# Batches joined by data alone in a convolution, attention and expert kernel

## The chip, the cores and the metric

The kernel runs on one core of one Trainium2 chip. The metric is the device time of one execution in microseconds (us), lower is better. A core has TensorE (PE in the profile, its weight loads are PEld), VectorE (DVE), ScalarE (ACT), GpSimd (POOL) and SyncE (SP), which here only issues transfers. Each engine works through its own instruction queue in order; a q behind its name means the engine's sequencer, which handles waits, branches and the issue of transfers. Engines wait for each other by semaphores.

## What is computed

The input is four images of 64 x 64 pixels with 128 channels in fp32. For each image:

```
c1 = conv3x3(elu(x), W1) + b1
a, b = split(conv3x3(c1, W2) + b2)
c3 = a * sigmoid(b)
q, k, v = c3 @ Wq + bq, c3 @ Wk + bk, c3 @ Wv + bv      # 4, 4, 16 columns
atten = softmax of q k^T / 4 below the diagonal, times v
t = x + c3 + tile(atten, 8) @ W3 + b3
t = t + attention of 4 heads over all 4096 tokens (layernorm(t))
t = t + best 2 of 8 experts, weighted by the router (layernorm(t))
```

## The kernel before

One image is one batch; a batch goes through these stages, each in chunks of 512 tokens (J = 8 chunks). Each engine has one loop over the first three batches and a copy of the loop's body for the last.

- **Conv 1** (`x_to_channels`, `elu_min`, `elu_exp`, `elu`, `conv1`, `keep_conv1`): TensorE transposes a chunk of x, VectorE and ScalarE form the elu into the padded image `c0`, TensorE sums nine taps, ScalarE stores the sum, GpSimd transforms it to `c1v` (lines 530 to 533). For batch 0 it stands ahead of the loop; for the others it runs among the expert stage of the batch before.
- **Conv 2** (`conv2`, line 1366): 24 matmuls of 128x256 for a chunk, in four quarters of six. After each quarter, ScalarE (`keep_gate` line 676, `keep_a` line 681, `tanh` line 687) and VectorE (`quarter`, lines 894 to 905) take the sums out; the third quarter of a chunk (`n % QUARTER == 0 and q >= 2`) waits until VectorE has used the first, by the semaphore conv2_part_used. Chunks 0 and 1 stand at the start of a batch, then `project0` (line 1346) multiplies queries and keys of chunk 0, `high0` (ScalarE, line 668) and `split0` (VectorE) put their high and low parts into the tables `q0` and `k0`. Only some rows of these tables are written there: the others must be 0, and row 32 of `k0` must be 1.
- **First attention** over pairs of chunks (lines 1391 to 1446), then its result and the residual go to `xt`, whose last chunk is ready with the semaphore t0_stored.
- **Layernorm and projection** (`norm` line 1011, `normalise` line 1021, `to_channels` line 1507, `keys`, `queries`, `values`): VectorE normalises tiles of 128 tokens, TensorE transposes and multiplies them. SyncE copies parts of the keys to the 96 rows of `kst` (line 480, 48 transfers) and of the queries to those of `qst` (line 468, 12 transfers a chunk). A row 96 of 1s in `kst` and of 0s in `qst` joins them; GpSimd writes it (lines 600 to 605) once the buffers that share its memory are read.
- **Second attention** (lines 1557, 1567, 1577, exponentials by ScalarE at line 777, sums by VectorE at line 1149): about 576 us of a batch's 1100.
- **Experts** (line 1740, ScalarE line 832, VectorE lines 1281 and 1284): TensorE's results of a token tile go to VectorE and ScalarE, GpSimd adds ScalarE's share (lines 621, 625), `finish` (lines 1260, 1262) ends a chunk and SyncE sends it out (line 490).

Between batches all five engines meet: at its end each adds 1 to the semaphore batch_done (ENGINES = 5) and at the top of the loop waits until it holds five more. SyncE adds its 1 only after the last output has landed. Right behind the meeting GpSimd runs `clear_tables`: it sets `q0`, `k0` and the free columns of `v0` (lines 559 to 566), and then adds b3 to x (line 584). VectorE waits for the tables ahead of its first `quarter`.

At the start SyncE waits until GpSimd has zeroed four buffers, issues 39 transfers of constants and weights, and then the input in four quarters, W1 and W2. TensorE, ScalarE and VectorE wait until all weights have landed and three small preparations on VectorE (lines 855 to 861) are done.

## Time and profile before

| | |
|---|---|
| median of 3 runs | 4457.59 us (4456.52 to 4459.7) |
| the profiled execution | 4457.09 us, span 4455.3 us |
| busy, share of the span | PE 91%, DVE 75%, ACT 60%, POOL 11% |
| start to the end of conv 1 of batch 0 | 105.7 us |
| start of conv 2 of batches 0 to 3 | 109.4, 1214.0, 2316.4, 3409.5 us |

The profile lists instructions with start and length, and behind an instruction, in brackets, how long its engine had been idle and which instruction released it. A release through batch_done or through a table is shown with the sequencer that added last (POOLq, SPq). The granted clock (PEclk) is a share of TensorE's full 2.4 GHz; 0.50 is the lower level of 1.2 GHz.

### The profile page before, as it was taken

What the parts mean: (1) busy time and instruction counts of PE and PEld (TensorE: products, weight loads), DVE (VectorE), ACT (ScalarE), POOL (GpSimd) and SP (SyncE); (2) the same over time, 40 slices, a digit from 0 to 9 for tenths busy, and PEclk for the clock granted to TensorE, in tenths of its full rate; (3) what the DMA queues carried; (4) which work ended last, traced back from release to release, by engine and by line L of the source; (5) the groups of instructions that cost most, each with busy time, mean ns of one, the idle gap of its engine ahead of it and who ended that gap; (6) DMA issues with size and microseconds to landing.
All of it is one profiled execution on the core that took longest, in us unless ns stands there. A gap on an engine that the chain in (4) does not pass through costs nothing. (4 is left out here: it accounts for less than half of the span.)

```text
span 4455.3 us, 63310 instructions
## 1 busy us (share of the span) xinstructions
PE 4070.0 (91%) x21088; PEld 2032.1 (46%) x21088; DVE 3321.4 (75%) x4120; ACT 2657.6 (60%) x3325; POOL 469.5 (11%) x424
## 2 busy tenths in 40 slices
PE   6897999998899799999889969999988997999987
PEld 3663444444465344444446534444445643444434
DVE  1475899995557589999556759999945666999986
ACT  1134788883313388888232448888813244888873
POOL 2102000001410200000240020000024002000002
PEclk9899999998989999999899989999989998999998
DMA  1002000001000200000100020000010002000000
GB/s 51 1 1 51 21 15 8 15 8 36 20 1 1 64 8 15 14 10 8 36 20 1 1 64 15 8 15 8 8 35 20 1 1 64 15 8 15 15 2 19
DMA packets 75908, 80.40 MB, mean 18 GB/s; under 512 B 12816, under 2 KB 57008, under 8 KB 75568
## 3 DMA queue, kind: packets, MB, share of 16 engines
q1 hardware_dynamic: 75568, 76.07, 6.9%
q8 instruction: 189, 3.10, 0.3%
q14 instruction: 151, 1.24, 0.1%
HBM read 17.30 MB, written 8.39 MB: 6 GB/s over the span
## 5 line engine op out<-in xcount | busy, mean ns | idle before, releaser
L777 ACT ACTIVATE prob<-ps 128x1024 f32<-128x1024 f32 x2048 | 1943.6, 1033 | 355.0 <-PE ps L1557 349.8
L1149 DVE TENSOR_TENSOR psums<-psums,prob 128x2048 f32<-128x2048 f32 x704 | 1605.7, 2281 | 27.5 <-ACT prob L777 1.9
L1557 PE MATMUL ps<-qst,kst 97*128 97x512 f32 x4096 | 1201.1, 423 | 28.6 <-DMA qst<-hi 21.6
L1557 PEld LDWEIGHTS ps<-qst,kst 97*128 97x128 f32 x4096 | 705.7, 190 | 796.4 <-ACT prob L777 636.2
L1567 PE MATMUL ps<-prob,v 128*32 128x512 f32 x8192 | 1018.1, 601 | 0.0
L1145 DVE TENSOR_TENSOR psums<-prob 128x2048 f32<-128x2048 f32 x160 | 366.4, 2290 | 178.0 <-ACT prob L777 178.0
L715 ACT ACTIVATE prob<-ps 128x1024 f32<-128x1024 f32 x288 | 288.7, 1022 | 346.9 <-PE ps L1413 346.9
L1366 PE MATMUL ps<-c1v,w 128*128 128x256 f32 x1536 | 436.3, 408 | 50.2 <-SPq L494 28.5
L1567 PEld LDWEIGHTS ps<-prob,v 128*32 128x32 f32 x8192 | 198.1, 109 | 454.9 <-issue 344.4
L1366 PEld LDWEIGHTS ps<-c1v,w 128*128 128x128 f32 x1536 | 307.8, 205 | 127.7 <-issue 55.5
L942 DVE TENSOR_REDUCE mx<-ps 128x1 f32<-128x512 f32 x448 | 298.5, 689 | 82.9 <-PE ps L1391 81.4
L1391 PE MATMUL ps<-k,q 128*128 128x512 f32 (+2 forms) x576 | 288.7, 510 | 38.7 <-DVE mx L942 22.7
L1324 PE MATMUL ps<-c,w 128*128 128x512 f32 x576 | 273.3, 628 | 14.8 <-DMA w<-in_L_conv_W 7.9
L1740 PE MATMUL ps<-ew,xhT 128*128 128x512 f32 x512 | 229.1, 601 | 0.0
L1413 PE MATMUL ps<-q,k 128*128 128x512 f32 x576 | 201.6, 442 | 16.2 <-ACT prob L715 16.2
L832 ACT ACTIVATE prob<-ps,psums 128x128 f32<-128x128 f32 x512 | 145.9, 368 | 114.2 <-PE ps L1740 114.2
L512 POOL MEMSET c<- 128x66 f32 x4 | 0.6, 160 | 1818.8 <-DVE xt L1167 1818.8
L1324 PEld LDWEIGHTS ps<-c,w 128*128 128x128 f32 x576 | 112.8, 202 | 146.5 <-issue 136.4
L1577 PE MATMUL ps<-psums,ones 128*32 128x512 f32 x1280 | 167.4, 595 | 7.6 <-DVE psums L1149 7.6
L1426 PE MATMUL ps<-prob,v 128*32 128x512 f32 x1152 | 159.5, 627 | 9.6 <-POOL prob L593 9.6
L1391 PEld LDWEIGHTS ps<-k,q 128*128 128x128 f32 x576 | 107.5, 190 | 129.6 <-DVE mx L942 87.7
L621 POOL TENSOR_TENSOR prob<-prob 128x1024 f32<-128x1024 f32 x32 | 75.3, 2353 | 805.3 <-ACT prob L832 805.3
(171 smaller groups left out, 2996.3 us busy)
## 6 DMA issues: line engine op xcount, KB each, us to landing
kst<-prob SPq DMA_DIRECT2D x192, 128.0 KB, 2.4
qst<-hi SPq DMA_DIRECT2D x256, 64.0 KB, 2.0
prob<-in_x SPq DMA_DIRECT2D x16, 512.0 KB, 6.8
qst<-lo SPq DMA_DIRECT2D x128, 64.0 KB, 2.0
out<-work SPq DMA_DIRECT2D x32, 256.0 KB, 2.3
w<-in_L_conv_W SPq DMA_DIRECT2D x12, 384.0 KB, 6.2
w<-in_L_conv_W SPq DMA_DIRECT2D x4, 576.0 KB, 7.7
ew<-in_L_ffn_expert_w SPq DMA_DIRECT2D x1, 512.0 KB
```

What stands on the lines that cost most here:

```text
L715: act.activation(prob[:, n % RING, 0:2, :], ps[:, bank:bank + 2, :], ACT.Exp, scale=0.25).then_inc(s_e0, 1)
L777: act.activation(prob[:, kt % RING, 2 * h2:2 * h2 + 2, :], ps[:, bank:bank + 2, :], ACT.Exp, scale=float(P) ** -0.5).then_inc(s_e1, 1)
L942: ins = dve.tensor_reduce(mx[:, qt, c:c + 1], ps[:, m % 2, :], AX_X, ALU.max)
L1145: dve.tensor_tensor(group, prob[:, (kt - 1) % RING, :, :], prob[:, kt % RING, :, :], ALU.add).then_inc(s_sum, 1)
L1149: dve.tensor_tensor(group, group, prob[:, kt % RING, :, :], ALU.add).then_inc(s_sum, 1)
L1324: last = mm(ps[:, sum_bank1(j), :], w1[:, k, :], inner(c0, j, k // 3, k % 3), start=(k == 0), stop=(k == 8))
L1366: last = mm(ps[:, conv_bank(j) + q % 2, at:at + PART], w2[:, part, ky, P * half:P * half + P], c1v[:, part, r:r + ROWS, :], start=(ky == 0 ...
L1391: mm(ps[:, k % 2, 0:w], q0[:, j, P * qt:P * qt + P], k0[:, c, 0:w], start=True, stop=True).then_inc(s_ms, 1)
L1413: last = mm(ps[:, pair_bank0(n) + k, :], k0[:, kt // CT, P * (kt % CT):P * (kt % CT) + P], q0[:, j, :], start=True, stop=True)
L1557: last = mm(ps[:, bank + i, :], kst[0:97, h, P * kt:P * kt + P], qst[0:97, c % 2, h, :], start=True, stop=True)
L1567: last = mm(ps[D * h:D * h + D, 6, :], v1[:, kt, D * h:D * h + D], prob[:, kt % RING, h, :], start=(kt == 0), stop=(kt == T - 1))
L1740: last = mm(ps[:, 2 * (t % 3) + half, :], xhT[:, P * t:P * t + P], ew[:, 4 * half:4 * half + 4, :], start=True, stop=True)
```

## The change

The meeting goes: each engine waits only for what it needs. `q0` and `k0` are set by four ScalarE instructions of 128x2048 that stand between the first steps of a batch; a new column pair of the constants (C_ROW) gives their bias, 1 in row 32 for `k0`. GpSimd clears only columns of `v0`. Row 96 of `kst` and `qst` comes by five transfers from row 32 (1s) and row 33 (0s) of `k0`. At the start SyncE first issues constants, b1, the first quarter of x, W1, the rest of x and W2, and only then waits for the zeroed buffers and issues the 33 smaller transfers and the expert weights; the preparations on VectorE stand behind its elus of batch 0, and TensorE and ScalarE wait for constants and b1 alone (s_w0) until conv 1 of batch 0 is done. `high0` uses another quarter of `work` (1 in place of 2), since quarters 2 and 3 may still be on their way out; ScalarE waits for the outputs only ahead of the second attention (s_sent).

```diff
@@ sync
-            sp.wait_ge(s_zero, 4)
-            for dst, src in weight_loads:
-                sp.dma_start(dst, src).then_inc(s_w, 16)
...
             def batch(b, last):
-                sp.wait_ge(s_batch, b * ENGINES + ENGINES)
-                sp.sem_inc(s_none, 1)
+                sp.wait_ge(s_table, b * 4 + 4)
+                sp.wait_ge(s_conv2, 4 * (b * J + J))
+                for h in range(H - 1):
+                    sp.dma_start(kst[96:97, h, :].bitcast(F32),
+                                 k0[32:33, :, :].bitcast(F32).rearrange("p j n -> p (j n)")).then_inc(s_row, 16)
+                sp.wait_ge(s_t0s, b * J + J)
+                sp.dma_start(kst[96:97, H - 1, :].bitcast(F32),
+                             k0[32:33, :, :].bitcast(F32).rearrange("p j n -> p (j n)")).then_inc(s_row, 16)
+                sp.dma_start(qst[96:97, :, :, :].bitcast(F32).rearrange("p u h n -> p (u h n)"),
+                             k0[33:34, :, :].bitcast(F32).rearrange("p j n -> p (j n)")).then_inc(s_row, 16)
...
-                sp.sem_inc(s_batch, 1)
-
-            load_batch(0)
-            sp.sem_inc(s_batch, 1)
+                sp.sem_inc(s_sent, 1)
+
+            sp.dma_start(con[:, :], consts).then_inc(s_w0, 16)
+            sp.dma_start(b1[:, :], a["L0_conv_b1"].rearrange("(c o) -> c o", o=1)).then_inc(s_w0, 16)
+            load_x(0, 0)
+            load_w1()
+            for q in range(1, 4):
+                load_x(0, q)
+            load_w2()
+            sp.wait_ge(s_zero, 4)
+            for dst, src in weight_loads:
+                sp.dma_start(dst, src).then_inc(s_w, 16)
+            sp.sem_inc(s_sent, 1)
@@ gpsimd
-            def clear_tables(b):
-
-                pool.memset(q0[:, :, :].bitcast(F32), 0.0).then_inc(s_table, 1)
-                pool.memset(k0[:, :, :].bitcast(F32), 0.0).then_inc(s_table, 1)
+            def clear_values():
+
                 pool.memset(v0[:, :, DV + 1:32], 0.0)
...
-                pool.memset(k0[32:33, :, :].bitcast(F32), 1.0).then_inc(s_table, 1)
...
-                pool.memset(kst[96:97, 0:3, :].bitcast(F32), 1.0)
-
-                pool.wait_ge(s_t0s, b * J + J)
-                pool.sem_inc(s_none, 1)
-                pool.memset(qst[96:97, :, :, :].bitcast(F32), 0.0)
-                pool.memset(kst[96:97, 3, :].bitcast(F32), 1.0).then_inc(s_bp, 1)
@@ scalar
+                def set_table(dst, first, one_in_row):
+
+                    act.activation(dst[:, first:first + J // 2, :].rearrange("p j n -> p (j n)"),
+                                   ones32[:, 0:1].broadcast_to([P, HALF]), ACT.Identity,
+                                   bias=con[:, C_ROW + one_in_row:C_ROW + one_in_row + 1],
+                                   scale=0.0).then_inc(s_table, 1)
...
                 act.wait_ge(s_q1, b * J + 1)
+                act.wait_ge(s_row, b * 80 + 80)
...
+                act.wait_ge(s_sent, b + 1)
                 for c in range(J):
                     chunk(c)
...
-                act.wait_ge(s_ys, b * T + T)
-                act.sem_inc(s_batch, 1)
@@ vector
-                dve.wait_ge(s_table, b * 5 + 5)
                 for j in range(2):
                     for q in range(4):
                         quarter(j, q)
+                dve.wait_ge(s_table, b * 4 + 4)
+                dve.wait_ge(s_v0set, b + 1)
                 split0(0)
@@ tensor
-            pe.wait_ge(s_prep, PREP)
+            pe.wait_ge(s_w0, 32)
...
-                pe.wait_ge(s_batch, b * ENGINES + ENGINES)
-                pe.sem_inc(s_none, 1)
...
-                pe.wait_ge(s_bp, b * 2 + 1)
+                pe.wait_ge(s_row, b * 80 + 80)
...
-                pe.wait_ge(s_y, b * T + T)
-                pe.sem_inc(s_batch, 1)
+                pe.wait_ge(s_yu, b * T + T)
+                pe.wait_ge(s_ys, b * T + T)
+                pe.wait_ge(s_ebu, b * J + J)
```

On TensorE, at the end of the loop's body before: the last expert matmuls, the branch back to the loop's top, and behind it the body of the last batch, which starts with conv 2 (ew are expert weights, c1v the transformed image).

```order
L1740 MATMUL ps<-ew,xhT 128x512 [waits last_experts_scaled,first_experts_used]
L1740 MATMUL ps<-ew,xhT 128x512
L1746 REGISTER_ALU [waits expert_multiplied]
L1746 COMPARE_AND_BRANCH
L1366 MATMUL ps<-c1v,w 128x256 [waits batch_done,conv1_transformed,conv2_weights_transformed]
```

The same place after the change.

```order
L1734 MATMUL ps<-ew,xhT 128x512 [waits last_experts_scaled,first_experts_used]
L1734 MATMUL ps<-ew,xhT 128x512
L1741 REGISTER_ALU [waits expert_bias_used,last_experts_scaled,first_experts_used]
L1741 COMPARE_AND_BRANCH
L1360 MATMUL ps<-c1v,w 128x256 [waits conv1_transformed,conv2_weights_transformed]
```

The wait for the meeting stood behind the branch; the waits for the readers of the last products now stand ahead of it.

On ScalarE, the first steps of a batch before (psums<-ps are `keep_gate` and `keep_a`, psums<-psums is `tanh`, work<-ps is `high0`).

```order
L676 ACTIVATE psums<-ps 128x256 [waits conv2_summed]
L686 REGISTER_ALU
L687 ACTIVATE psums<-psums,b2h 128x512 [waits conv2_part_used]
L680 REGISTER_ALU
L681 ACTIVATE psums<-ps,b 128x256 [waits conv2_summed]
L668 ACTIVATE work<-ps,bqk0m,con 64x512 [waits qk0_multiplied]
```

And after the change, for the second chunk of a batch.

```order
L668 ACTIVATE psums<-ps 128x256 [waits conv2_summed]
L683 ACTIVATE k<-ones,con 128x2048
L678 REGISTER_ALU
L679 ACTIVATE psums<-psums,b2h 128x512 [waits conv2_part_used]
L672 REGISTER_ALU
L673 ACTIVATE psums<-ps,b 128x256 [waits conv2_summed]
L683 ACTIVATE k<-ones,con 128x2048
L660 ACTIVATE work<-ps,bqk0m,con 64x512 [waits qk0_multiplied]
```

Two settings of a table went in for each of the first two chunks, one behind `keep_gate` and one behind `keep_a`.

## Rows read from the trace of the kernel before

**Rows 1.** Timeline of the start: start us, length us, engine, line, operation.

```profile
2.39 0.40 SPq L452 DMA_DIRECT2D con<-in_constants  x1
2.84 1.37 SPq L452 DMA_DIRECT2D b<-in_L_conv_b  x3
...
20.08 3.95 SPq L456 DMA_DIRECT2D prob<-in_x  x4
...
24.30 1.97 PE L1312 MATMUL ps<-con,prob 128*128 128x128 f32 x8 [24.30 <-DMA prob<-in_x]
```

**Rows 2.** Waits of SyncE's queue: us in total, times, longest us.

```profile
SPq L452 <- POOL bqk L508: 1.6, 1, 1.6
```

**Rows 3.** Timeline of the first stretch of batch 0.

```profile
109.40 7.13 PE L1366 MATMUL ps<-c1v,w 128*128 128x256 f32 x24 [3.69 <-POOLq L574]
...
120.73 0.42 DVE L894 TENSOR_TENSOR psums<-psums,ps 128x256 f32<-128x256 f32 x1 [37.73 <-POOLq L568]
...
121.54 18.42 PE L1366 MATMUL ps<-c1v,w 128*128 128x256 f32 x72 [5.01 <-DVE psums L895]
...
141.00 0.77 ACT L668 ACTIVATE work<-ps,bqk0m,con 64x512 fp32r<-64x512 f32 x1 [3.12 <-PE ps L1346]
```

**Rows 4.** Windows: us, busy of PE, PEld, DVE, ACT, POOL, granted clock, DMA.

```profile
121.50:126.90 5.40, 5.36 (x13) 4.28 (x14) 0.69 (x1) 0.72 (x1) 5.40 (x1) 0.50 0.01 3
126.90:140.00 13.10, 13.10 (x62) 11.29 (x61) 4.33 (x9) 2.06 (x4) 2.93 (x1) 1.00 0.00 0
```

**Rows 5.** Timeline between batches 0 and 1.

```profile
1207.43 0.34 DVE L1284 SCALAR_TENSOR_TENSOR psums<-ps,psums 128x128 f32<-128x128 f32 x1
...
1213.99 7.96 PE L1366 MATMUL ps<-c1v,w 128*128 128x256 f32 x24 [9.76 <-SPq L494]
...
1225.92 17.49 PE L1366 MATMUL ps<-c1v,w 128*128 128x256 f32 x72 [3.97 <-DVE psums L895]
```

**Rows 6.** Timeline between batches 2 and 3.

```profile
3403.66 0.34 DVE L1284 SCALAR_TENSOR_TENSOR psums<-ps,psums 128x128 f32<-128x128 f32 x1
...
3409.50 7.59 PE L1366 MATMUL ps<-c1v,w 128*128 128x256 f32 x24 [9.04 <-SPq L494]
...
3421.40 18.83 PE L1366 MATMUL ps<-c1v,w 128*128 128x256 f32 x72 [4.31 <-DVE psums L895]
```

**Rows 7.** TensorE's branch at the loop's end (line 1746): ns min/median/max, first and last start us.

```profile
L1746 PEldq COMPARE_BRANCH  x3: 85/3695/3732, 1204.5 to 3400.7; - x3
```

**Rows 8.** Timeline of the first layernorm of batch 0.

```profile
389.97 10.33 POOL L600 MEMSET kst<- 1x12288 f32 x1 [0.15 <-POOL prob L593]
...
397.54 2.81 DVE L1011 TENSOR_SCALAR rstd<-mv 128x32 f32<-128x32 f32 x1
...
401.25 7.31 DVE L1021 TENSOR_SCALAR work<-xt,rstd,nmr 128x128 f32<-128x128 f32 x8
...
403.74 3.65 POOL L605 MEMSET kst<- 1x4096 f32 x1
...
407.60 2.13 PE L1507 MATMUL ps<-con,work 128*128 128x128 f32 x8 [14.35 <-DVE work L1021]
```

**Rows 9.** Timeline of the second layernorm of batch 3, where GpSimd is idle.

```profile
4344.63 2.14 DVE L1021 TENSOR_SCALAR work<-xt,rstd,nmr 128x128 f32<-128x128 f32 x8
...
4345.89 1.41 PE L1507 MATMUL ps<-con,work 128*128 128x128 f32 x5 [7.72 <-DVE work L1021]
```

**Rows 10.** Timeline from the keys of batch 0 to the second attention.

```profile
416.86 31.67 SPq L480 DMA_DIRECT2D kst<-prob  x48
...
432.67 0.68 ACT L745 ACTIVATE hi<-ps,bqkv 128x512 fp32r<-128x512 f32 x1
```

**Rows 11.** ScalarE's groups by form: count, busy us, mean ns, idle before.

```profile
L777 ACT ACTIVATE prob<-ps 128x1024 f32<-128x1024 f32 x2048 | 1943.6, 1033 | 355.0 <-PE ps L1557 349.8 <-PE ps L1567 5.1
```

**Rows 12.** Transfers of the page: count, KB each, median us from issue to landing.

```profile
qst<-hi SPq DMA_DIRECT2D x256, 64.0 KB, 2.0
prob<-in_x SPq DMA_DIRECT2D x16, 512.0 KB, 6.8
```

More of the change, by code:

```diff
@@ L52, in constants @@
     c[p, C_HEAD + p // D] = 1.0
+    c[32, C_ROW + 1] = 1.0
     c[:, C_DESC:C_DESC + E] = np.arange(E, 0, -1)
@@ L72 @@
 F_STEPS = J * (3 + CT * (E // 2))
-ENGINES = 5
 def group_of(kt):
@@ L287, in conv_hybrid_kernel @@
         s_w = sem("weights_loaded")
+        s_w0 = sem("constants_and_bias1_loaded")
         s_zero = sem("rows_zeroed")
         s_prep = sem("weights_ready")
-        s_batch = sem("batch_done")
+        s_sent = sem("results_sent")
         s_none = sem("unused")
@@ L296, in conv_hybrid_kernel @@
         s_border = sem("borders_zero")
-        s_table = sem("tables_zero")
+        s_table = sem("key_and_query_tables_set")
+        s_v0set = sem("value_table_set")
         s_xT = sem("x_transposed")
@@ L347, in conv_hybrid_kernel @@
         s_bnd = sem("bound_ready")
+        s_row = sem("row_96_stored")
         s_flag = sem("flag_ready")
@@ L448, in _, with load_x, load_w1, load_w2 @@
         def _(sp):
-            sp.wait_ge(s_zero, 4)
-            for dst, src in weight_loads:
-                sp.dma_start(dst, src).then_inc(s_w, 16)
-            def load_batch(b):
-                for q in range(4):
-                    sp.dma_start(xin[:, 8 * q:8 * q + 8, :], x_tok[b][:, 8 * q:8 * q + 8, :]).then_inc(s_x[q], 16)
+            def load_x(b, q):
+                sp.dma_start(xin[:, 8 * q:8 * q + 8, :], x_tok[b][:, 8 * q:8 * q + 8, :]).then_inc(s_x[q], 16)
+            def load_w1():
                 sp.dma_start(w1[:, :, :], a["L0_conv_W1"].rearrange("kh kw i o -> i (kh kw) o")).then_inc(s_cw[0], 16)
+            def load_w2():
                 for k, part in enumerate((0, 1, 3)):
@@ L486, in batch @@
                     sp.sem_inc(s_none, 1)
-                    load_batch(b + 1)
+                    for q in range(4):
+                        load_x(b + 1, q)
+                    load_w1()
+                    load_w2()
                 for j in range(J):
@@ L555, in transform_conv1 @@
                         transform_weights(n)
[L557 to L560 removed]
+            def clear_values():
                 pool.memset(v0[:, :, DV + 1:32], 0.0)
[L562 to L568 removed]
+                pool.memset(v0[:, :, DV:DV + 1], 1.0).then_inc(s_v0set, 1)
             clear_borders()
             transform_conv1(0)
[L572 to L574 removed]
+            pool.wait_ge(s_w, 16 * len(weight_loads))
             def batch(b, more):
[L577 to L580 removed]
+                clear_values()
                 for q in range(4):
@@ L637, in _ @@
         def _(act):
-            act.wait_ge(s_prep, PREP)
+            act.wait_ge(s_w0, 32)
             def elu_exp(n, j):
@@ L667, in high0 @@
                         act.wait_ge(s_qk0s, b * J + j)
-                    act.activation(work[0:64, 2, :].bitcast(F32R), ps[0:64, query_key_bank(j), :], ACT.Identity,
+                    act.activation(work[0:64, 1, :].bitcast(F32R), ps[0:64, query_key_bank(j), :], ACT.Identity,
                                    bias=bqk0m[:, 0:1], scale=con[0:64, C_MASK:C_MASK + 1]).then_inc(s_hm0, 1)
@@ L691, in batch @@
                     keep_gate(j)
+                    set_table((q0, k0)[j], 0, j)
                     tanh(j)
                     keep_a(j)
+                    set_table((q0, k0)[j], J // 2, j)
                 high0(0)
@@ L880, in _ @@
                 elu(0, j)
-            dve.sem_inc(s_batch, 1)
+            dve.wait_ge(s_w, 16 * len(weight_loads))
+            dve.tensor_scalar(wqk0[:, :], wqk0[:, :], 0.5, None, ALU.mult)
+            dve.tensor_scalar(wv0[:, :], wv0[:, :], 0.5, None, ALU.mult)
+            dve.tensor_copy(w3[:, P:P + 1], con[:, C_DEN:C_DEN + 1])
+            dve.tensor_reduce(w3[:, 0:P], w3all[:, :, :].rearrange("p h c -> p c h"), AX_X, ALU.add)
+            dve.tensor_scalar(b2h[:, :], b2[:, 1:2], 0.5, None, ALU.mult)
+            dve.scalar_tensor_tensor(bqkv_abs[:, :], bqkv[:, :], -1.0, bqkv[:, :], ALU.mult, ALU.max).then_inc(s_prep, 1)
+            dve.tensor_tensor(bqk0m[:, :], bqk0[:, :], con[0:64, C_MASK:C_MASK + 1], ALU.mult).then_inc(s_prep, 1)
+            dve.wait_ge(s_prep, PREP)
             def batch(b, more):
@@ L913, in split0 @@
                         last = dve.scalar_tensor_tensor(dst[0:16, j, :], ps[at:at + 16, query_key_bank(j), :],
-                                                        bqk0[at:at + 16, 0:1], work[at:at + 16, 2, :],
+                                                        bqk0[at:at + 16, 0:1], work[at:at + 16, 1, :],
                                                         ALU.add, ALU.subtract)
@@ L1074, in batch @@
                     values(j)
-                dve.wait_ge(s_bp, b * 2 + 2)
+                dve.wait_ge(s_bp, b + 1)
                 dve.wait_ge(s_flag, b + 1)
```

42 lines of the change are left out of this document (6 added, 36 removed).

## The prediction

> **What bounds the kernel now.** I read the page's table of busy time first: TensorE is busy for 91% of the span, so what can be won is its idle time at a few places, and each place is judged by what ended that idle time. The timeline of the start shows TensorE's first instruction at 24.30 us, released by the first quarter of x, which SyncE issued only at 20.08 behind the constants and weights [rows 1]; SyncE in turn had waited 1.6 us for GpSimd's zeros [rows 2]. The timelines of the four batch starts show two idle gaps each in conv 2. The first, ahead of it, ends with GpSimd's transform in batch 0 [rows 3] and with SyncE's last addition to batch_done elsewhere [rows 5, 6]. The second, 4 to 5 us long, comes after two quarters, because VectorE waits for GpSimd's tables [rows 3]. The timeline of the first layernorm shows a third, less obvious place: two VectorE instructions take much longer there than their shape explains, and both end when GpSimd's one-row memsets do [rows 8, 9]. The long attention stages are limited by work that the change does not touch.
>
> **The change part by part.** The sum is made against the profiled execution of 4457.09 us (span 4455.3 and 1.8 around it), 0.5 below the median of 4457.59.
>
> *Start.* Without the wait of 1.6 us SyncE's first issue can stand at 2.39 - 1.6 = 0.79 [rows 1, 2]. The constants take 0.40, b1 a third of 1.37 = 0.46, so the first quarter of x is issued at about 1.7. Before, TensorE followed that issue by 24.30 - 20.08 = 4.2 us; it then starts at 5.9: -18.4. If the quarter, now issued alone, needs the median landing time of 6.8 us [rows 12], the start is 8.5: -15.8. I take the pair seen at the same place. The 33 weight transfers, the expert weights and VectorE's preparations move behind x; their cover is conv 1, some 80 us long after that start (24.3 to 105.7 before), against the 18 us of issues between constants and x [rows 1]: nothing. GpSimd's transform still releases conv 2 and moves along with conv 1.
>
> *Start of batch 0.* The gap of 3.69 us is GpSimd's last transform and stays. The second stall, 5.01, goes: the table sets are now ScalarE's (below), and VectorE's quarters stand ahead of its wait for them. With the stall goes its after-effect. After it the first 5.4 us run at a granted clock of 0.50, the next 13.10 at 1.00 [rows 4]. At the full clock five quarters of conv 2 fill those 13.10 us, 2.6 each (a quarter is 12 rows of the trace); the six quarters behind the stall would take 15.6 in place of 18.42: another 2.8. Together -7.8.
>
> *Starts of batches 1 and 2.* The last reader of the expert products on VectorE ends at 1207.43 + 0.34 = 1207.77, and conv 2 begins at 1213.99 [rows 5]. In between lie the output, its landing, and the meeting. What is left is a handoff and TensorE's branch. Two of the three branches take 3.7 us [rows 7]; before, the first began at 1204.5 and was over by 1208.2, under SyncE's work. Now the waits stand ahead of it, so it is exposed: 1207.77 + 0.7 for handoff and start (from L894 to the next matmul are 0.8 us, L894's own 0.42 included [rows 3]) + 3.7 = 1212.2, a gain of 1.8. This is the moved step with a price: if the branch were covered, 3.6 more would come. The second stall saves 3.97, its after-effect 17.49 - 15.6 = 1.9 [rows 5]. That is -7.7, twice. The first two quarters still run after a gap of some 8 us; I leave their 7.96 as it is.
>
> *Start of batch 3.* The loop is left there, and the third branch takes 85 ns [rows 7]. VectorE ends at 3404.00; 0.7 and 0.1 later, at 3404.8, conv 2 can start in place of 3409.50: -4.7. Stall 4.31, after-effect 18.83 - 15.6 = 3.2 [rows 6]: together -12.2.
>
> *Row 96.* During the memset of line 600 (389.97 to 400.30) VectorE's 128x32 instruction of line 1011 lasts 2.81 us and ends at 400.35; during the following ones, to 407.39, eight normalises last 7.31 [rows 8]. In the second layernorm of batch 3, with GpSimd idle, the eight take 2.14 [rows 9], 0.27 each, and the smaller 128x32 can't take more. Without the memsets: 397.54 + 0.27 + 0.90 (400.35 to 401.25, the steps between) + 1.26 (first normalise to first transpose [rows 9]) = 399.97, where TensorE now has 407.60: -7.6; the same memsets stand in every batch's body, so -30.5 in all. The gain must be carried on. SyncE's 48 copies of keys follow from TensorE's results of the same stage, and the transfers of row 96 that stand ahead of them are issued when xt is ready (about 397.4), two at 0.66 each (31.67 for 48 [rows 10]), over long before the first copy would go out (416.86 - 7.6 = 409.2). The three other rows go out after the last conv 2 quarter, far earlier. Nothing else is queued behind them. `hi` (line 745) and TensorE now wait for these rows; in the trace `hi` runs at 432.67 [rows 10], 425.0 after the gain, 27.6 us after the issue. A transfer inside the chip memory into one row isn't in the trace; its nearest rows are 2.0 us for 64 KB and 6.8 us for 512 KB [rows 12], both far inside 27.6. At nothing, then; the cover is the keys stage.
>
> *Table sets on ScalarE.* A 128x2048 isn't in the trace. Its nearest row is 128x1024 at 1033 ns [rows 11]; twice that is 2.07, and fixed cost can only lower it. The lower bound is one 1.03. ScalarE is idle for some 3 to 4.7 us ahead of each of the steps in question, 3.12 of it ahead of `high0` [rows 3]. So a set hides behind TensorE's next quarter (2.6 us): nothing. Uncovered it is 1.9 a batch for the last one, and 4 x 4 x 1.9 = 30 if all were. Other waits (outputs sent, v0 set) concern work done tens of us earlier.
>
> Sum: -18.4 - 7.8 - 15.4 - 12.2 - 30.5 = -84.3, so 4372.8 us, with its own range of 4365 to 4381 (start +2.6; clock after a gap one quarter longer or shorter at low level, 2.6 twice or so).
>
> **The rivals.** *The back branch is cheap.* Rows 7 measure it where TensorE waits for nothing else, and 3.7 against 85 ns with the same instruction speaks for a real price of going back. Against: the record could hold something that doesn't recur when the branch stands behind waits. Without it 2 x 3.6 = 7.2 less: 4366.
>
> The Trainium skill, "Advanced Engine Details and Errata", section Control Flow Timing, gives a compare-and-branch about 108 ns. The exit of 85 ns agrees, the two of 3.7 us differ, and by that page the sum is this rival's.
>
> *A new wait takes the place of the tables.* Each of the four sets stands ahead of `tanh` or `keep_a`, which release VectorE and so TensorE's third quarter. If one set a batch is on the path, 4 x 1.9 = 7.6 comes back: 4380; if all sixteen are, 30: 4403. Idle times of 3 us or more against 2.07 speak against it.
>
> *VectorE is held by something else.* If lines 1011 and 1021 are slow for another reason than GpSimd's memsets, or the change doesn't free VectorE there since other GpSimd work moves into the place (line 609 follows), the 30.5 stay: 4403. That line 1011 ends 0.05 us behind the memset of line 600 [rows 8] speaks against.
>
> *Slower than before: the row transfers.* They land in one row of the memory, and `hi` and all that follows waits for them, in every batch. They decide once landing takes over 27.6 us, and the kernel is slower than before once it takes over 27.6 + 84.3/4 = 48.7: at 60 us it would be 4372.8 + 4 x 32.4 = 4502. The 64 KB row at 2.0 us speaks against it; that every row of the trace spreads over more partitions than one speaks for it.
>
> **How the numbers follow.** The forecast has 0.78, the cheap branch 0.08, the new wait 0.06, VectorE held 0.05, slow row transfers 0.03. The prediction is the forecast's 4373. The range, 4363 to 4386, holds the forecast, the cheap branch and the smaller end of the new wait; left out are VectorE held, the slow transfers and the larger end, some 0.1, and misses of single terms. A measurement of this kernel can tell about 0.2%, 9 us; all cases but the last are further below 4457.6 than that. Faster 0.95, same 0.02 (slow transfers that eat just the gain), slower 0.03.
>
> **What would show it.** In the profile of the changed kernel TensorE begins at about 6 us; conv 2 of batch 0 begins near 91 and has no idle that VectorE's `quarter` ends after its second quarter; its 72 rows take near 15.6 at a granted clock of 1.00. The branch at the loop's end stands between VectorE's last expert instruction and conv 2, 3.7 long, twice. The normalising instruction of line 1011's kind takes under 0.3 us and eight normalises about 2.1 in all four batches. Sets of 128x2048 take about 1.9, with no stall of TensorE behind them; row 96 lands within 7 us. It would be wrong if TensorE waits ahead of the second attention for row 96, if conv 2 waits for `tanh`, or if the keys stage, started 7.6 us earlier, is held up at its end by SyncE's copies.

## The result and the profile after

The changed kernel takes 4378.92 us (median of 4 runs, 4372.72 to 4381.99), the kernel before 4457.06 (4 runs): a ratio of 0.9828, 95% interval 0.9812 to 0.9843, or 78 us less. The forecast was 4373, with a range of 4363 to 4386. The profiled execution took 4372.72 us, its span is 4371.0; against the 4455.3 of before that is 84.3 less, as much as the sum of the steps. That the two are equal is in part luck, as the part on why the prediction was right shows. The sum went by one execution; the median of the changed kernel lies 6 us above its profiled one.

The page of the changed kernel, first table (busy us, share, instructions):

```profile
PE 4061.8 (93%) x21088; PEld 2021.6 (46%) x21088; DVE 3291.3 (75%) x4120; ACT 2687.8 (61%) x3341; POOL 357.1 (8%) x400
```

TensorE's busy time is what it was (4061.8 against 4070.0 us); GpSimd lost 112 us, above all its memsets, and ScalarE gained 30, about its sixteen settings of 1.99 us. The span shrank around TensorE's work.

**The start.** Timeline of the changed kernel (start us, length us, engine, line; the idle time and its releaser in brackets), which answers to [rows 1]:

```profile
0.83 0.40 SPq L506 DMA_DIRECT2D con<-in_constants  x1
1.28 0.42 SPq L507 DMA_DIRECT2D b<-in_L_conv_b  x1
1.75 0.43 SPq L452 DMA_DIRECT2D prob<-in_x  x1
...
6.82 1.97 PE L1309 MATMUL ps<-con,prob 128*128 128x128 f32 x8 [6.82 <-DMA prob<-in_x]
```

The first quarter of x is issued at 1.75 (1.7 was worked out), but takes 5.07 us to TensorE's start in place of 4.2. TensorE begins 17.5 us earlier.

**Conv 2 of batch 0**, which answers to [rows 3, 4]: TensorE and ScalarE in the timeline, and two windows (us, busy of PE, PEld, DVE, ACT, POOL, granted clock, DMA).

```profile
91.66 22.67 PE L1360 MATMUL ps<-c1v,w 128*128 128x256 f32 x96 [3.29 <-POOL c1v L552]
...
96.08 0.38 ACT L668 ACTIVATE psums<-ps 128x256 f32<-128x256 f32 x1 [6.99 <-PE ps L1360]
96.36 1.99 ACT L683 ACTIVATE q<-ones,con 128x2048 fp32r<-128x2048 f32 x1
99.66 0.72 ACT L679 ACTIVATE psums<-psums,b2h 128x512 f32<-128x512 f32 x1 [1.30 <-DVE psums L897]
```

```profile
91.66:97.00 5.34, 5.34 (x17) 4.42 (x18) 0.50 (x2) 0.92 (x2) 5.34 (x3) 0.68 0.00 0
97.00:105.00 8.00, 8.00 (x39) 7.04 (x38) 2.49 (x6) 4.44 (x4) 3.91 (x1) 1.00 0.01 2
```

The 24 and 72 rows of [rows 3] are one stretch of 96 without a gap; after its first 5 us the granted clock is 1.00. A setting of half a table takes 1.99 us (2.07 was the upper bound), and ScalarE is still idle for 1.30 behind it.

**Between batches 0 and 1**, which answers to [rows 5, 7]: the timeline, and then TensorE's instructions of line 1741 (ns min/median/max).

```profile
1176.62 0.34 DVE L1282 SCALAR_TENSOR_TENSOR psums<-ps,psums 128x128 f32<-128x128 f32 x1
...
1178.91 0.49 POOL L578 MEMSET v<- 128x480 f32 x1
1179.01 0.69 DVE L1260 TENSOR_TENSOR work<-work,prob 128x512 f32<-128x512 f32 x1 [1.15 <-POOL prob L621]
1179.35 0.15 POOL L579 MEMSET v<- 128x32 f32 x1
1179.43 8.97 POOL L590 TENSOR_TENSOR xt<-prob,b 128x4096 f32<-128x4096 f32 x1
```

```profile
1181.06 22.96 PE L1360 MATMUL ps<-c1v,w 128*128 128x256 f32 x96 [7.45 <-issue]
```

```profile
L1741 PEldq COMPARE_BRANCH  x3: 85/3380/3648, 1177.1 to 3342.7; - x3
```

Conv 2 begins 4.10 us behind VectorE's last expert instruction (6.22 before), and nothing ends that idle time but TensorE's own sequencer ("issue"): the branch begins at 1177.1, and the two that go back to the loop's top take 3.38 and 3.65 us. It is exposed, as the forecast had it.

**The first layernorm of batch 0**, which answers to [rows 8]:

```profile
374.75 0.18 DVE L1009 TENSOR_SCALAR rstd<-mv 128x32 f32<-128x32 f32 x1
...
375.84 2.14 DVE L1019 TENSOR_SCALAR work<-xt,rstd,nmr 128x128 f32<-128x128 f32 x8
...
377.02 2.14 PE L1501 MATMUL ps<-con,work 128*128 128x128 f32 x8 [6.61 <-DVE work L1019]
```

From VectorE's instruction of line 1009 to the first transpose 2.27 us, where it was 10.06. The five transfers of row 96, in the table of issues (count, KB each, median us to landing), land nearly as fast as the nearest row of before, 2.0 us in [rows 12]:

```profile
kst<-k SPq DMA_DIRECT2D x16, 16.0 KB, 2.2
...
qst<-k SPq DMA_DIRECT2D x4, 16.0 KB, 2.2
```

**The stages of all runs.** The span of each profiled run falls into six parts, read from its timeline: *start* (to TensorE's first product of conv 2 in batch 0), *G* (the three gaps from VectorE's last expert instruction to conv 2), *S* (conv 2 to the first product of the first attention, four times), *F* (from there to VectorE's last statistics ahead of the first layernorm), *L* (from there to the first transpose) and *R* (from there to VectorE's last expert instruction). The 7 us behind the last of these belong to the last output. Medians are of the timed runs; those with the same letter shared a chip.

| kernel | median | start | G | S | F | L | R |
|---|---|---|---|---|---|---|---|
| before (first profile) | 4457.06 | 109.4 | 17.9 | 165.7 | 970.0 | 40.4 | 3144.9 |
| changed (first profile) | 4378.92 | 91.7 | 8.4 | 136.0 | 976.0 | 9.3 | 3142.9 |
| a: changed, second | 4381.43 | 91.9 | 8.5 | 136.8 | 985.9 | 9.3 | 3144.3 |
| a: old start | 4398.91 | 109.1 | 8.3 | 136.9 | 980.9 | 9.3 | 3139.7 |
| a: sets twice | 4373.64 | 91.9 | 8.6 | 136.2 | 973.2 | 9.3 | 3146.9 |
| a: tables by GpSimd | 4395.90 | 92.5 | 8.3 | 156.0 | 977.0 | 9.3 | 3139.1 |
| b: before with rows alone | 4432.85 | 110.5 | 18.4 | 165.3 | 978.2 | 9.3 | 3142.4 |
| b: before, other form | 4427.57 | 109.9 | 17.8 | 165.4 | 974.4 | 9.4 | 3145.5 |
| b: waits behind the branch | 4364.82 | 93.7 | 0.9 | 134.4 | 973.3 | 9.3 | 3145.6 |
| b: own banks | 4363.49 | 91.5 | -6.3 | 143.1 | 967.0 | 9.3 | 3141.9 |
| c: changed, third | 4379.42 | 93.5 | 8.2 | 138.2 | 983.6 | 9.3 | 3138.3 |
| c: memsets back | 4405.88 | 92.9 | 8.5 | 134.1 | 976.3 | 40.4 | 3140.4 |
| c: waits behind the branch | 4371.54 | 92.4 | 0.9 | 136.3 | 973.8 | 9.3 | 3141.3 |
| c: tables behind the addition | 4392.44 | 92.8 | 8.1 | 155.8 | 970.8 | 9.3 | 3142.2 |

The kernel before had 4458.21 beside a, 4451.7 beside b and 4458.37 beside c.

### The profile page after: what moved, and what is told of

Read it like the earlier page. It is cut to its first block, busy times and chain, and to the rows that moved or that the text cites. A ratio compares the mean times of both kernels' runs of the same rounds, so it can differ in the third digit from the quotient of the medians.

```text
span 4371.0 us, 63261 instructions
## 1 busy us (share of the span) xinstructions
PE 4061.8 (93%) x21088; PEld 2021.6 (46%) x21088; DVE 3291.3 (75%) x4120; ACT 2687.8 (61%) x3341; POOL 357.1 (8%) x400
## 4 chain that ended last, share of the span: by engine, by line
PE 83%; DVE 6%; SPq 4%; issue 3%; ACT 3%; DMA 1%; POOL 0%; ACTq 0%; DVEq 0%; POOLq 0%
PE ps L1551 24%; PE ps L1561 22%; PE ps L1360 8%; PE ps L1321 6%; PE ps L1734 5%; PE ps L1420 3%; PE ps L1407 3%; SPq L487 3%; PE ps L1385 3%; PE ps L1571 3%; ACT prob L779 1%; DVE mx L940 1%; DVE psums L1147 1%; PE ps L1395 1%; PE ps L1672 1%
## 5 line engine op out<-in xcount | busy, mean ns | idle before, releaser
L1360 PE MATMUL ps<-c1v,w 128*128 128x256 f32 x1536 | 424.9, 400 | 22.8 <-issue 14.6
L1734 PEld LDWEIGHTS ps<-ew,xhT 128*128 128x128 f32 x512 | 95.7, 192 | 108.2 <-issue 104.4
```

What stands on the lines that cost most here:

```text
L1360: last = mm(ps[:, conv_bank(j) + q % 2, at:at + PART], w2[:, part, ky, P * half:P * half + P], c1v[:, part, r:r + ROWS, :], start=(ky == 0 ...
L1734: last = mm(ps[:, 2 * (t % 3) + half, :], xhT[:, P * t:P * t + P], ew[:, 4 * half:4 * half + 4, :], start=True, stop=True)
```

## The experiments

**Is row 96 worth 31 us, and is it the memsets that hold VectorE?** The theory: GpSimd's one-row memsets hold VectorE's TENSOR_SCALARs. The rival: those are slow for another reason. Three runs. The first does this part of the change alone:

```diff
@@ sync, in batch (kernel before)
+                sp.wait_ge(s_table, b * 5 + 5)
+                sp.wait_ge(s_conv2, 4 * (b * J + J))
...
+                    sp.dma_start(kst[96:97, h, :].bitcast(F32), ...).then_inc(s_row, 16)
...
@@ gpsimd
-                pool.memset(kst[96:97, 0:3, :].bitcast(F32), 1.0)
...
-                pool.memset(qst[96:97, :, :, :].bitcast(F32), 0.0)
-                pool.memset(kst[96:97, 3, :].bitcast(F32), 1.0).then_inc(s_bp, 1)
...
```

ScalarE and TensorE wait for these rows by s_row, as in the changed kernel.

> The kernel before with one part of the change alone: row 96 comes by the five transfers from the table of keys, and GpSimd's three memsets of one row are gone; the meeting, the start and GpSimd's tables stay. If those memsets held VectorE in the first layernorm, the first transpose stands 2.3 us behind VectorE's first instruction there in place of 10.06, four times, and the kernel is 30 to 31 us faster than before. If VectorE was slow there for another reason, or the transfers hold the second attention up, it is within 5 us of before.

The stage L fell from 40.4 to 9.3 us, 31.1 as expected. The median fell by 18.9, a ratio of 0.9954 (0.9940 to 0.9968); that is neither of the two cases, and the whole 31 lie outside that interval. Start, G, S and R are within 3 us of before; F is 8 us longer than in the profile of before. The reverse run takes the changed kernel and puts the memsets back in place of the transfers.

> The changed kernel with row 96 by GpSimd's memsets as before, and none of the five transfers. In the trace of the kernel before with the transfers alone the stage from VectorE's last statistics to the first transpose fell from 10.10 to 2.30 us in each batch, 31.1 in all, and yet its median was only 19 us lower. If the 31 are real and the shortfall was the granted clock of single runs, this is 27 to 35 us slower than the changed kernel. If some 10 us are given back whenever that wait goes, it is 15 to 23 us slower. The stage itself is 10.1 us again in all four batches in both cases.

L is 10.1 us again in each batch, and the median is 26.5 us above that of the changed kernel on the same chip (ratios to before 0.9889, 0.9867 to 0.9912, and 0.9825, 0.9800 to 0.9850). That falls between the two cases, and so close to the first that the intervals don't part them. So the stage's 31 us are shown, and of them 19 to 27 came out at the end.

The third run leaves memsets and meeting as they were and only writes the held instructions in another form:

```diff
-                    dve.tensor_scalar(rstd[:, :], mv[:, :, 1], 1e-5, None, ALU.add).then_inc(s_var, 1)
+                    dve.scalar_tensor_tensor(rstd[:, :], mv[:, :, 1], 1e-5, mv[:, :, 1], ALU.add, ALU.max).then_inc(s_var, 1)
...
-                        last = dve.tensor_scalar(work[:, j % 2, P * i:P * i + P], xt[:, t, :], rstd[:, t:t + 1],
-                                                 nmr[:, t:t + 1], ALU.mult, ALU.add)
+                        last = dve.scalar_tensor_tensor(work[:, j % 2, P * i:P * i + P], xt[:, t, :], rstd[:, t:t + 1],
+                                                        nmr[:, t:t + 1].broadcast_to([P, P]), ALU.mult, ALU.add)
```

> The kernel before, memsets and all, but VectorE's TENSOR_SCALAR of the layernorms (the 128x32 and the 128x128 ones) written as SCALAR_TENSOR_TENSOR with the same values, the second operand spread by a stride of 0. In the trace of before RECIPROCAL and SCALAR_TENSOR_TENSOR between the two held instructions run at their usual 0.35 and 0.19 us while a memset is on, and only the TENSOR_SCALARs are held. If it is that form alone which GpSimd's memset holds, this is 27 to 30 us faster than before with GpSimd's memsets untouched (10.3, 3.6 and 3.65 us); a normalise then takes about 0.34 in place of 0.27, some 0.1 to 0.5 us a layernorm. If the memset holds whatever VectorE does in that memory, it is within 3 us of before.

Its timeline of the first layernorm of batch 0:

```profile
387.96 10.34 POOL L600 MEMSET kst<- 1x12288 f32 x1 [0.15 <-POOL prob L593]
...
395.53 0.19 DVE L1011 SCALAR_TENSOR_TENSOR rstd<-mv 128x32 f32<-128x32 f32 x1
...
396.63 2.19 DVE L1021 SCALAR_TENSOR_TENSOR work<-xt,rstd,nmr 128x128 f32<-128x128 f32 x8
...
397.83 2.17 PE L1507 MATMUL ps<-con,work 128*128 128x128 f32 x8 [6.59 <-DVE work L1021]
398.24 3.51 POOL L604 MEMSET qst<- 1x4096 f32 x1
```

The memset runs on, and VectorE runs beside it: 0.19 us in place of 2.81, and eight normalises in 2.19, nearly the 2.14 of the undisturbed form. L fell to 9.4 us, as with the transfers. The kernel is 24 us faster than before (ratio 0.9946, 0.9932 to 0.9959; 27 to 30 were expected, so some 3 to 6 are missing here too). The theory is sharpened: GpSimd's memset holds TENSOR_SCALAR on operands in the chip memory (all tiles but `ps`, which is TensorE's result memory), and not VectorE as a whole. The Trainium skill, "SBUF — State Buffer", section SBUF: two separate sides, has this rule: a VectorE instruction in a mode that takes both ports, or one with two operands in that memory against a GpSimd instruction that reads it, and the GpSimd instruction lock each other out; the one that starts first keeps the shared ports for its whole length. The trace agrees: TENSOR_SCALAR is held, and a memset, which reads nothing, lets SCALAR_TENSOR_TENSOR pass; the next runs show an instruction of GpSimd that reads. That TENSOR_SCALAR runs in such a mode here no trace shows by itself.

**Which part of the change removed the stalls in conv 2?** The tables go back to GpSimd, VectorE's wait stays behind its eight quarters, and the meeting stays away:

```diff
+                pool.memset(q0[:, :, :].bitcast(F32), 0.0).then_inc(s_table, 1)
+                pool.memset(k0[:, :, :].bitcast(F32), 0.0).then_inc(s_table, 1)
...
+                pool.memset(k0[32:33, :, :].bitcast(F32), 1.0).then_inc(s_table, 1)
...
-                    set_table((q0, k0)[j], 0, j)
...
-                    set_table((q0, k0)[j], J // 2, j)
```

> The changed kernel with the two tables set by GpSimd again, by memsets at the start of its part of a batch, and none on ScalarE; no meeting, and VectorE's wait for the tables stays behind its first eight quarters. This tells which part of the change removed the stalls of 4 to 5 us in conv 2. If ScalarE had to take over the tables (GpSimd is too late, or its memsets hold VectorE's quarters), the stall is back, 4 to 8 us in each batch: 16 to 32 us slower than the changed kernel. If it was the place of VectorE's wait and the missing meeting, the memsets (about 9 us from the batch's start) are over before the wait at some 25 us, and the time is that of the changed kernel within 3 us. I hold the second for likelier, 0.6.

It is 14.5 us slower than the changed kernel beside it (ratio to before 0.9865, 0.9849 to 0.9880, against 0.9822, 0.9808 to 0.9836), and S is 19 us longer. That is just below the first case's 16 to 32, but not for its reason. Its timeline in batch 0:

```profile
99.99 3.50 POOL L585 MEMSET k<- 1x4096 f32 x1 [0.15 <-POOL v L581]
103.96 8.84 POOL L598 TENSOR_TENSOR xt<-prob,b 128x4096 f32<-128x4096 f32 x1 [0.46 <-POOLq L587]
...
105.69 7.65 DVE L908 SCALAR_TENSOR_TENSOR c<-psums 128x512 f32<-128x512 f32 x1
...
114.06 2.30 PE L1366 MATMUL ps<-c1v,w 128*128 128x256 f32 x5 [4.11 <-DVE psums L898]
```

The tables are set by 103.5, long before VectorE's wait, and VectorE's sums beside the memsets keep their usual 0.42 and 0.69 us. What the memsets did was to push GpSimd's addition of b3 back by 11 us, under a product of VectorE that reads two operands in the chip memory: 7.65 us in place of 0.69, ending 0.54 behind the addition (112.80). In the changed kernel the addition stands beside VectorE's sums with one operand in `ps`, and these are not held (0.42 at 96.50, 0.69 at 98.94, with the addition from 92.06 to 100.91). Neither case had that. If it is the cause, the tables are harmless behind the addition (the edit against the run just shown):

```diff
-                clear_values(b)
                 for q in range(4):
                     pool.wait_ge(s_x[q], b * 16 + 16)
...
                                    ALU.add).then_inc(s_xcp, 1)
+                clear_values(b)
```

> As the run with GpSimd's tables, but GpSimd first adds b3 to x (8.84 us, both operands and the result in the chip memory) and sets the tables behind it. In the run before this one GpSimd's memsets hid, and yet TensorE stood still: they pushed the addition back by 11 us, under VectorE's product of line 908 (128x512, both operands in the same memory), which took 7.65 and up to 9.31 us in place of 0.69 and ended when the addition did. If that meeting of addition and product was all, no product here lasts over 0.8 us, conv 2 takes 34.1 us to the first tile of the attention as in the changed kernel (there 40.2 and 42.5 in the worst batches), and the time is that of the changed kernel within 5 us. If GpSimd's tables are late or hold VectorE by themselves, the 15 us stay.

In batch 0 it came true: S is 32.4 us, and no product of line 908 lasts over 0.696. In batches 1 to 3 S is 42.0, 40.5 and 40.9, and the kernel is 13 us slower than the changed kernel beside it (ratio 0.9860, 0.9836 to 0.9884). The timeline between batches 0 and 1:

```profile
1172.96 1.49 POOL L629 TENSOR_TENSOR prob<-prob 128x512 f32<-128x512 f32 x1 [0.18 <-POOL prob L625]
1174.41 8.83 POOL L597 TENSOR_TENSOR xt<-prob,b 128x4096 f32<-128x4096 f32 x1
1174.48 9.31 DVE L1266 TENSOR_TENSOR work<-work,prob 128x512 f32<-128x512 f32 x1 [1.15 <-POOL prob L629]
1176.22 7.50 PE L1366 MATMUL ps<-c1v,w 128*128 128x256 f32 x24 [7.13 <-issue]
...
1187.22 0.42 DVE L897 TENSOR_TENSOR psums<-psums,ps 128x256 f32<-128x256 f32 x1 [3.43 <-issue]
```

The addition now starts 0.07 us ahead of VectorE's last step of the experts, which follows the same instruction of GpSimd, and holds it: 9.31 in place of 0.69. In the changed kernel two short memsets of `v0` stand between, VectorE's step starts 0.42 us ahead of the addition, and the addition lasts 8.97 in place of 8.83. So the expectation failed, and yet the mechanism behind it, the addition that holds VectorE, is shown again in another place: what counts at a batch's start is where GpSimd's 8.8 us addition falls. The changed order has two margins there: 0.42 us against VectorE's last expert step, and, in batch 0, some 4 us against its first product.

**Are ScalarE's sets hidden?** Each half table is set twice:

```diff
                     keep_gate(j)
-                    set_table((q0, k0)[j], 0, j)
...
+                    set_table(q0, 0, 0)
+                    set_table(k0, 0, 1)
...
-                    set_table((q0, k0)[j], J // 2, j)
+                    set_table(q0, J // 2, 0)
+                    set_table(k0, J // 2, 1)
```

> The changed kernel with eight settings of a half table on ScalarE in each batch in place of four (each half is set twice), so 8 us more of ScalarE's work a batch, 32 in all. The prediction put the four at nothing, hidden behind TensorE's quarters. In the trace of the changed kernel ScalarE is idle for 1.0 to 2.8 us ahead of its next step behind each set. If the four are hidden with that to spare, eight cost 0 to 1 us a batch, 0 to 4 us in all, since what comes late are steps that TensorE needs only chunks later. If the sets lie on the path, it is up to 32 us slower.

```profile
96.43 0.38 ACT L668 ACTIVATE psums<-ps 128x256 f32<-128x256 f32 x1 [7.14 <-PE ps L1364]
96.71 1.99 ACT L683 ACTIVATE q<-ones,con 128x2048 fp32r<-128x2048 f32 x1
98.60 1.99 ACT L683 ACTIVATE k<-ones,con 128x2048 fp32r<-128x2048 f32 x1
100.49 0.71 ACT L679 ACTIVATE psums<-psums,b2h 128x512 f32<-128x512 f32 x1
```

ScalarE's idle time ahead of `tanh` is used up, and S is 136.2 against 136.0 and 136.8: the doubled sets cost nothing, so the single ones are hidden with at least 8 us a batch to spare. Its median is 8 us below that of the changed kernel beside it (ratio 0.9808, 0.9793 to 0.9822); the intervals overlap, the difference stands in F, and nothing here ties it to the sets.

**The start.** SyncE's old order of issues in the changed kernel:

```diff
+            sp.wait_ge(s_zero, 4)
             sp.dma_start(con[:, :], consts).then_inc(s_w0, 16)
...
-            load_x(0, 0)
-            load_w1()
-            for q in range(1, 4):
-                load_x(0, q)
-            load_w2()
-            sp.wait_ge(s_zero, 4)
             for dst, src in weight_loads:
                 sp.dma_start(dst, src).then_inc(s_w, 16)
+            for q in range(4):
+                load_x(0, q)
+            load_w1()
+            load_w2()
```

> The changed kernel with SyncE's old start: the wait for the zeroed buffers first, then all constants and weights, then x, W1 and W2. The first term of the sum: if the 17.5 us that TensorE began earlier reach the end, this is 17.5 us slower than the changed kernel (16 to 19), and TensorE begins at about 24.3 us. The rival: the early start only makes conv 1 wait for W1 or for the weights' preparations later, and the loss at the end is under 10 us.

TensorE begins at 23.98, conv 2 of batch 0 at 109.1, and the median is 17.5 us above the changed kernel's (ratio 0.9871, 0.9856 to 0.9886). As far as medians can tell, the first term reaches the end whole.

**The branch.** TensorE's waits move behind the branch back:

```diff
@@ tensor
+            pe.sem_inc(s_yu, T)
+            pe.sem_inc(s_ys, T)
+            pe.sem_inc(s_ebu, J)
...
+                pe.wait_ge(s_yu, b * T + T)
+                pe.wait_ge(s_ys, b * T + T)
+                pe.wait_ge(s_ebu, b * J + J)
                 pe.wait_ge(s_w2v, b * 4 + 4)
                 conv2(0, 0, UNITS2)
...
-                pe.wait_ge(s_yu, b * T + T)
-                pe.wait_ge(s_ys, b * T + T)
-                pe.wait_ge(s_ebu, b * J + J)
```

The three additions at the top let the first batch pass; all other waits for s_ys, s_yu and s_ebu are raised by as much.

> The changed kernel with TensorE's three waits at a batch's end moved behind the branch, to the top of the next batch (the semaphores get a credit at the start so that the first batch passes). If the branch back of 3.4 to 3.65 us is real and exposed, it now runs while VectorE works on the last tiles, conv 2 of batches 1 and 2 starts 3.4 us earlier, and the kernel is 6 to 8 us faster than the changed kernel. If the branch is cheap and TensorE's start needs that time for something else, conv 2 starts as late as before: within 2 us of the changed kernel.

```profile
1172.72 0.34 DVE L1282 SCALAR_TENSOR_TENSOR psums<-ps,psums 128x128 f32<-128x128 f32 x1
...
1173.45 6.89 PE L1363 MATMUL ps<-c1v,w 128*128 128x256 f32 x23 [3.74 <-DVEq L1284]
```

The gaps are 0.39, 0.40 and 0.11 us: conv 2 follows VectorE at once, 7.5 us earlier in all. The two branches back are no shorter (3.36 and 3.86 us), but the first now begins at 1167.6, under VectorE's last tiles. On another chip than the changed kernel its ratio was 0.9804 (0.9791 to 0.9818). The two side by side:

> The kernel with TensorE's waits behind the branch again, next to the changed kernel on one chip. By the trace conv 2 starts 7.5 us earlier in all (the gaps behind VectorE's last expert instruction were 0.39, 0.39 and 0.11 us in place of 4.10, 3.83 and 0.44). Its median is 5 to 10 us below that of the changed kernel if nothing gives that back; within 3 us if the granted clock or VectorE's quarters do.

It took 4371.54 against 4379.42, 7.9 less (ratios 0.9811, 0.9789 to 0.9834, and 0.9825, 0.9800 to 0.9850). The medians differ by what the gaps show, which is in part luck: the intervals overlap, and F differs by 9.8 us between these two traces. By its gaps this version is ahead of the changed kernel; the medians alone don't show it. That the branch is cheap is refuted by the gaps.

The next step lets chunk 0 start as soon as its own banks are read (the edit against the run just shown, without the additions at the top, which are the same):

```diff
-                pe.wait_ge(s_yu, b * T + T)
-                pe.wait_ge(s_ys, b * T + T)
-                pe.wait_ge(s_ebu, b * J + J)
+                pe.wait_ge(s_yu, b * T + T - 2)
+                pe.wait_ge(s_ys, b * T + T - 2)
                 pe.wait_ge(s_w2v, b * 4 + 4)
                 conv2(0, 0, UNITS2)
+                pe.wait_ge(s_yu, b * T + T)
+                pe.wait_ge(s_ys, b * T + T)
+                pe.wait_ge(s_ebu, b * J + J)
```

> As the run with the waits behind the branch, and of them only what conv 2 of a chunk needs: chunk 0 waits until the third-last tile of the experts is taken out of its banks, chunk 1 for the rest. In the changed kernel TensorE ends its last expert product 3.4 us before VectorE takes the last tile out. Conv 2 then starts some 3.7 us behind the last product in batches 1 and 2 (only the branch is left) and 0.5 behind it in batch 3, in place of 7.45 and 3.8: 10 to 12 us faster than the changed kernel, and up to 5 more if the granted clock falls less after the shorter gap. If the start of conv 2 doesn't set the pace there, since VectorE's quarters come when VectorE is done with the experts anyway, it equals the run with the waits behind the branch.

```profile
1166.19 5.44 PE L1363 MATMUL ps<-c1v,w 128*128 128x256 f32 x24 [1.76 <-ACT prob L835]
1174.66 17.33 PE L1363 MATMUL ps<-c1v,w 128*128 128x256 f32 x72 [3.03 <-DVE psums L892]
```

```profile
1169.85 0.69 DVE L1260 TENSOR_TENSOR work<-work,prob 128x512 f32<-128x512 f32 x1 [1.16 <-POOL prob L621]
1173.86 0.42 DVE L891 TENSOR_TENSOR psums<-psums,ps 128x256 f32<-128x256 f32 x1 [3.32 <-issue]
```

G fell by another 7.2 us and S rose by 7 to 9 (to 143.1 from 136.3 and 134.4): the medians are equal (4363.49 and 4364.82). TensorE starts early and then waits 3.03 us for VectorE, which at 1170.54 ends its batch and needs 3.32 us for its own way back to the loop's top; ahead of batch 3, where the loop is left, the same idle time is 0.31. VectorE sets the pace there, as the second case had it.

**Three traces of one kernel.** The changed kernel was run twice more.

> The changed kernel again, unchanged, for its interval and a second trace on the chip of the three runs beside it. The first trace of it adds up to -84.1 us by stage. In it the first attention of batches 0 and 2 gave back 2.7 and 4.7 us of what the stalls in conv 2 had won, with a granted clock of 0.81 and 0.85 there in place of 0.90. If that is the throttle's doing in this one execution, the give-back stands at another place in this trace (other batches, other sizes) and the time lies 75 to 86 us below before. If it belongs to the changed order, batches 0 and 2 show it again, within 1 us.

> The changed kernel once more, as the neighbour on the same chip of the three others, and as a third trace of its conv 2 and first attention. Those stages took 1112.0 and 1122.7 us in the two traces so far; where the throttle deals the clock by chance, this one lies between 1105 and 1128, with the longer batches at other places than 0 (first trace) or 1 and 3 (second).

Start, G, S and L repeat to about 2 us, but F is 976.0, 985.9 and 983.6, and most long batches change places. The windows from conv 2 to the last statistics of each batch, first in the first trace of the changed kernel, then in the second:

```profile
91.66:374.71 283.05, 258.80 (x1200) 159.55 (x1200) 164.19 (x392) 103.68 (x117) 22.96 (x35) 0.92 0.00 1
...
3342.93:3616.35 273.42, 249.14 (x1200) 155.38 (x1200) 165.19 (x394) 103.66 (x117) 24.66 (x36) 0.96 0.01 2
```

```profile
91.89:372.07 280.18, 255.76 (x1200) 157.75 (x1200) 164.12 (x392) 103.72 (x117) 23.03 (x35) 0.93 0.00 1
...
3345.29:3627.28 281.99, 258.21 (x1200) 159.93 (x1200) 165.34 (x394) 103.74 (x117) 24.71 (x36) 0.92 0.01 2
```

Batch 3 takes 273.42 us at a granted clock of 0.96 and 281.99 at 0.92, with the same 1200 products; VectorE's, ScalarE's and GpSimd's work is equal to 0.2 us. So it is the granted clock in the first attention that moves the time of single executions. That the give-back in batches 0 and 2 was chance is less clear than the expectations had it. Batch 0 is long in the first trace (F 248.9 us) and not in the second (246.1, as before), but it is among the long ones of the third again (281.3 us from conv 2 to the statistics). Batch 2 took 243.3, 244.0 and 247.3 us in the three, above the 238.7 of before each time; there it is the kernel before that was short, as the two other kernels with its stalls took 246.0 and 245.4. The timed runs agree on the clock: the kernel before took 4443.7 us at a mean clock of 0.956 and 4456.8 at 0.952 beside b, 4440.2 at 0.956 and 4467.0 at 0.950 beside c.

## Why the prediction was right

- **Start, -18.4.** Measured 17.5 in TensorE's start and 17.5 at the end (old start). The 0.9 that is missing is the landing, 5.07 us where 4.2 was taken; it lies inside the bound of 6.8. One reading was off: [rows 3] shows the gap of 3.69 us ahead of conv 2 in batch 0 as released by the meeting (POOLq), not by the transform, so it did not quite stay and became 3.29.
- **The stalls of conv 2 and their after-effect, 27.1 in the four batches** (7.8 + 2 x 5.9 + 7.5). S fell from 165.7 to 136.0, by 29.7. Batch 0 came out as worked out (22.67 us for the 96 rows against 7.13 + 15.6); the excess lies in the others, where 22.96, 22.38 and 22.34 us stand against 23.6, 23.6 and 23.2, since the first two quarters had been left as they were. The place was right. Of the reason one part was missing: the wait's new place alone doesn't win them. With GpSimd's tables behind that wait 19 of the 29.7 are lost again, since GpSimd's addition then falls under VectorE's product or last sum.
- **Gaps: 1.8, 1.8 and 4.7.** Measured 2.1, 2.4 and 5.1 (6.22, 6.19 and 5.50 became 4.10, 3.83 and 0.44). The exposed branch was priced 3.7 and took 3.38 and 3.65; the handoff ahead of it was put too high, at 0.7, where the whole gap ahead of batch 3 is 0.44. Hiding the branch gives the 7 us that the forecast named. The Trainium skill's 108 ns ("Advanced Engine Details and Errata", section Control Flow Timing) is near the branch that leaves the loop, here 85 ns, and far from the two taken back to the loop's top.
- **Row 96, -30.5.** The stage gave 31.0 or 31.1 in every trace without the memsets or with the other form, and nothing with the memsets back. VectorE held by something else is refuted by these runs, and slow row transfers too: they land in 2.2 us, L is 2.3 us and TensorE's second attention starts as far behind the first transpose as before (50.3 against 50.4 us in batch 0).
- **Sets at nothing.** Shown with 8 us a batch to spare; the rival of a new wait falls.
- **What was mis-sized: the carry to the end.** The forecast's steps add up to 84.3, and one execution showed that, but by errors that cancel. The measured steps add up to 88.1 (start 17.7, gaps 9.5, S 29.7, row 96 31.1); the first attention, which the sum took as untouched, gave back 6.0 (F 970.0 to 976.0), and R won 2.0. The medians show 78, 77 and 79. For row 96 alone, too, 19 to 27 of the 31 came out.
- **Whether the shorter waits cause that is open.** F is 970.0, 978.2 and 974.4 with before's stalls, and 976.0, 985.9, 980.9 and 983.6 in the changed kernel and its old start, 7 us more on the mean, at granted clocks of 0.91 to 0.96 in each batch. But the runs with the waits behind the branch, with the sets twice and with the memsets back had 973 to 976, and the one with own banks 967.0. Over the batches of all fourteen traces the first attention takes 244.4 us on the mean where conv 2 runs through without a stall (34 batches) and 243.3 where it stalls (22): 1.1 us a batch, little beside the spread of 238.7 to 248.9. What does follow the order is the clock in its first 35 us: 0.80 or 0.85 in all 34 batches without a stall, but 0.90 in 10 of the 22 with one. So a part of the give-back may belong to the change, and its size is not shown. The range of 4363 to 4386 covered it, but for a reason that it hadn't named.

## What to carry to other kernels

Where engines meet only for safety, look at what stands beside the meeting: here two of the three largest terms were issues at the start (17.7 us) and one-row memsets that held VectorE's instructions in a quite different stage (31.1). An instruction of VectorE that lasts many times its usual length and ends with one of GpSimd is probably held by it; move the GpSimd work, or write VectorE's instruction in another form, and check where the moved work falls next, since the same addition was harmless in one place and held VectorE for 7.65 or 9.31 us in others, and half a microsecond decided it in one of them. Put an engine's waits behind its branch back to a loop's top, and judge differences below the clock's spread by stages and not by medians.

## What was not expected of the hardware

- GpSimd's memset of one row holds VectorE's TENSOR_SCALAR (2.81 us in place of 0.18) but not SCALAR_TENSOR_TENSOR on the same data (0.19); GpSimd's addition of two operands holds SCALAR_TENSOR_TENSOR (7.65 in place of 0.69) and TENSOR_TENSOR (9.31 in place of 0.69) when both their operands lie in the chip memory, but not the sums with one operand in `ps` (0.42 and 0.69 beside it).
- VectorE, too, takes 3.3 us back to the top of a loop (0.31 at the exit); it was in the way only where TensorE was there first, or where VectorE itself came late.
- The kernel before on one chip varies by 13 to 28 us between runs, along with the mean granted clock.
